# Bidirectional WKV and two mixture-of-experts layers on eight cores: far sums, first expert product transposed, output weighting and orders changed

**Profiler page.** How to read it: one execution, slowest core, us unless ns; L and a number is a source line. 1 busy time by engine, 2 the same in 40 slices (tenths; PEclk the granted TensorE clock), 3 DMA queues, 4 the chain that set the end, 5 groups by cost and what they waited for, 6 DMA issues and landing times.

```text
span 82.5 us, 813 instructions; the slowest of 8 cores (80.7 to 82.5 us)
## 1 busy us (share of the span) xinstructions
PE 67.1 (81%) x232; PEld 42.8 (52%) x232; DVE 53.4 (65%) x131; ACT 31.1 (38%) x59; POOL 21.9 (27%) x44
## 2 busy tenths in 40 slices
PE   4999910959999578791199999999997999999940
PEld 3778700548679475780194444545655435454400
DVE  1069999999999999999999999451159400000300
ACT  6065346796664530194495432200040502020020
POOL 5009754195037264120007520810000000000000
PEclk9999997555999999999955599999999999999998
DMA  0898899999999600000000000000000000000033
GB/s 5 239 240 215 234 228 298 315 342 348 280 205 338 274 34 0 0 0 0 0 0 0 0 0 0 0 0 0 0 0 4 0 0 0 8 0 0 0 127 127
DMA packets 3172, 7.96 MB, mean 97 GB/s; under 512 B 480, under 2 KB 480, under 8 KB 3168
## 3 DMA queue, kind: packets, MB, share of 16 engines
q1 hardware_dynamic: 3168, 7.91, 33.2%
HBM read 7.39 MB, written 0.52 MB: 96 GB/s over the span
## 4 chain that ended last, share of the span: by engine, by line
PE 47%; DVE 41%; issue 5%; ACT 3%; DVEq 0%; ACTq 0%
PE ps L711 18%; PE ps L738 17%; DVE far_state L245 10%; DVE f L241 9%; DVE f L255 6%; PE ps L618 5%; DVE eu L225 4%; PE ps L678 3%; PE ps L682 2%; PE ps L727 2%; DVE x L328 1%; DVE f L272 1%; PE ps L696 1%; DVE sig L339 1%; DVE euv L356 1%
## 5 line engine op out<-in xcount | busy, mean ns | idle before, releaser
L711 PE MATMUL ps<-wa,w 128*128 128x512 f32 x32 | 17.0, 676 | 0.0
L738 PE MATMUL ps<-wb,ht 128*128 128x512 f32 x32 | 14.3, 595 | 0.1
L618 PE MATMUL ps<-warm 128*128 128x256 f32 x28 | 10.4, 536 | 2.1 <-DVE warm L361 1.2
L255 DVE TENSOR_TENSOR_SCAN f<-ps,far_state,f 128x256 f32<-128x256 f32 x16 | 11.1, 728 | 0.2 <-ACT f L447 0.2
L241 DVE TENSOR_TENSOR_SCAN f<-ps,g 128x256 f32<-128x256 f32 x16 | 10.6, 665 | 0.0
L245 DVE TENSOR_TENSOR_SCAN far_state<-ps,g 128x256 f32<-128x256 f32 x16 | 10.5, 657 | 0.0
L711 PEld LDWEIGHTS ps<-wa,w 128*128 128x128 f32 x32 | 6.5, 218 | 6.5 <-issue 6.5
L618 PEld LDWEIGHTS ps<-warm 128*128 128x128 f32 x28 | 7.3, 274 | 4.1 <-DVE f L241 1.6
L738 PEld LDWEIGHTS ps<-wb,ht 128*128 128x128 f32 x32 | 5.8, 190 | 6.5 <-issue 6.2
L419 DVE COPY eu<-ps 128x512 f32<-128x512 f32 x1 | 0.7, 693 | 12.8 <-PE ps L738 12.8
L557 POOL TENSOR_TENSOR g<-g,k_all 128x256 f32<-128x256 f32 x8 | 5.9, 754 | 8.5 <-ACT g L441 8.5
(11 more groups left out here) (91 smaller groups left out, 86.9 us busy)
## 6 DMA issues: line engine op xcount, KB each, us to landing
wa<-wa_dram SPq DMA_DIRECT2D x4, 512.0 KB, 10.8
wb<-wb_dram SPq DMA_DIRECT2D x4, 512.0 KB, 16.7
w<-w_dram SPq DMA_DIRECT2D x4, 256.0 KB, 9.9
k_all<-k_dram SPq DMA_DIRECT2D x3, 256.0 KB, 6.4
x_sb<-x_dram SPq DMA_DIRECT2D x1, 512.0 KB, 8.2
out_dram<-eu SPq DMA_DIRECT2D x2, 256.0 KB, 2.1
k_all<-k_dram SPq DMA_DIRECT2D x1, 272.0 KB, 3.7
ga<-ga_dram SPq DMA_DIRECT2D x1, 272.0 KB, 8.5
```

The source lines that it names most:

```text
L255: V.tensor_tensor_scan(back, d, back, far_state[:, s % 2, a, 0:1], ALU.mult, ALU.add).then_inc(bwd_done, 1)
L618: MM(ps[:, bank, 0:256], warm[:, 0:P], warm[:], start=True, stop=True)
L711: mm = MM(h_ps[:, half, t, :], cond1[:, k, t * P:(t + 1) * P], wa[:, k, half * 512:(half + 1) * 512], start=k == 0, stop=k == CT - 1, skip ...
L738: mm = MM(y_ps[:, t, :], ht[:, q, part], wb[:, 2 * q + e, :], start=False, stop=q == PAIRS - 1 and e == 1, skip_group_check=True)
```

**Timings so far.**

| what | value |
| --- | --- |
| time, median of 3 runs | 90.42 us (90.25 to 91.02) |
| span of the profiled execution (slowest core, core 3) | 82.5 us |
| spans of the eight cores | 80.7 to 82.5 us |
| busy: TensorE, its weight loads | 67.1 us (81%), 42.8 us |
| busy: VectorE, ScalarE, GpSimd | 53.4 us (65%), 31.1 us (38%), 21.9 us (27%) |
| chain that ended last | TensorE 47%, VectorE 41%, issue 5%, ScalarE 3% |
| mean granted TensorE clock of core 3 | 0.913 |
| granted clock, 15 to 20 us and 40 to 45 us | 0.50 and 0.58 |
| stores of the output | 2 of 256 KB, 2.1 us from issue to landing |

**Task.**

```python
def bi_wkv(r, k, v, w, u, time_emb):            # called with k = v
    tf = sigmoid(sum(time_emb))
    decay = exp(-exp(w)) * (0.5 + 0.5 * tf)      # one per channel
    ek, ekv = exp(min(k, 30)), exp(min(k, 30)) * v
    df, nf = forward scans of ek, ekv            # a = a * decay + x_t
    db, nb = the same scans backward in time
    euk = exp(min(u + k, 30))
    return sigmoid(r) * (nf + nb - ekv + euk * v) / max(df + db - ek + euk, 1e-8) * (0.8 + 0.2 * tf)

def ffn0(x):   # 8 experts of rank 16, top 2 of softmax(x @ gate.T), weights normalised, times 16
    return x @ W.T + sum_e wmat[:, e] * (x @ A[e].T @ B[e].T)

def ffn1(x):   # 8 experts of rank 128, top 2 of softmax(x / norm(x) @ router_w), weights normalised
    return sum_e combine[:, e] * (x @ Wa[e] @ Wb[e])

x = x + ffn0(bi_wkv(x, k, k, w0, u0, cond))      # x, k: (4, 512, 512), float32
x = x + ffn1(bi_wkv(x, k, k, w1, u1, cond))
```

**Modification.**

- The far state is no longer scanned. For each unit ScalarE multiplies a ramp 0..255 by the logarithm of the decay, GpSimd adds the clamped k, ScalarE takes the exponential with a running sum (the denominator's state), and VectorE multiplies by k with a running sum (the numerator's state).
- TensorE adds the bonus for all four units of layer 0 instead of three.
- The top two are chosen with one MAX8 over padded logits in PSUM, MATCH_REPLACE and exponentials of all eight differences, without indices and one-hot rows.
- The first expert product puts the expert's hidden channels on the output partitions, 256 tokens in the columns, so that nothing is turned before the second product. x1 is turned by TensorE and copied by ScalarE to y_sb.
- The second product of every expert and token tile has a bank of its own out of six; VectorE multiplies it by the expert's weight and adds it to y_sb. The last one is split in halves, as is the last store.
- Loads are fewer and larger, a small one with the header goes through ScalarE's queue, and the order of the work on each engine is new. Separate buffers replace shared ones.

```diff
-PE_UNITS = CT - 1
...
+Y_BANKS = (4, 5, 0, 1, 2, 3)
+PE_UNITS = (0, 1, 2, 3)
+SB_UNITS = tuple(s for s in range(UNITS) if s not in PE_UNITS)
...
+            for h in range(2):
+                part = slice(h * 256, (h + 1) * 256)
+                sp.wait_ge(y_added, 2 * NE + h)
+                sp.dma_start(out_d[1][:, part], y_sb[:, 1, part]).then_inc(y_out, 16)
+            sp.wait_ge(y_out, 48)
...
+            def forward(s, a):
...
-                    forward = V.tensor_tensor_scan(f[:, s, a, :], d, g[:, ct, a, 0:NEAR], 0.0, ALU.mult, ALU.add)
...
-                    V.tensor_tensor_scan(far_state[:, s % 2, a, :][:, ::-1], d, g[:, ct, a, NEAR:][:, ::-1], 0.0,
-                                         ALU.mult, ALU.add).then_inc(far_done, 1)
...
+                V.tensor_tensor_scan(f[:, s, a, :], col(dec, s).broadcast_to([P, NEAR]), ek[:, ct, a, :], 0.0,
+                                     ALU.mult, ALU.add).then_inc(fwd_done, 1)
+            def far_values(s):
+                dve.wait_ge(far_e_done, s + 1)
+                V.scalar_tensor_tensor(ex[:, s, :], ex[:, s, :], 1.0, k_sb[:, s % CT, NEAR:], ALU.mult, ALU.mult,
+                                       accum_out=far[:, s, 1:2]).then_inc(far_v_done, 1)
+            def backward(s, a):
+                if a == 0:
+                    dve.wait_ge(scaled_done, s + 1)
+                    dve.wait_ge(far_e_done, s + 1)
+                else:
+                    dve.wait_ge(far_v_done, s + 1)
+                back = f[:, s, a, :][:, ::-1]
+                V.tensor_tensor_scan(back, col(dec, s).broadcast_to([P, NEAR]), back, far[:, s, a:a + 1],
+                                     ALU.mult, ALU.add).then_inc(bwd_done, 1)
...
+            def top2_front(l):
+                lg = router_ps if l else gate_ps
+                dve.wait_ge(logits_done, l + 1)
+                for t in range(TT):
+                    V.max(mx[:, l, t, :], lg[:, t, 0:PICK]).then_inc(max_done, 1)
+                dve.wait_ge(max_done, TT * (l + 1))
+                V.tensor_tensor(dl[:, l], lg[:, :, 0:NE], mx[:, l, :, 6:7].broadcast_to([P, TT, NE]), ALU.subtract
+                                ).then_inc(delta_done, 1)
+                V.tensor_tensor(d2[:, l], mx[:, l, :, 7], mx[:, l, :, 6], ALU.subtract).then_inc(second_done, 1)
+                if l == 1:
+                    dve.wait_ge(norms_done, 1)
+                    V.tensor_scalar(rn[:], ss_ps, NORM_MIN ** 2, None, ALU.max).then_inc(ssmax_done, 1)
+                for t in range(TT):
+                    V.match_replace(picked[:, l, t, :], mx[:, l, t, :], lg[:, t, 0:PICK], PICKED).then_inc(picked_done, 1)
+            def top2_back(l):
+                dve.wait_ge(e2_done, l + 1)
+                if l == 0:
+                    V.tensor_scalar(rec[:, l], d2[:, l], 1.0, 1.0 / ALPHA, ALU.add, ALU.mult).then_inc(den2_done, 1)
+                else:
+                    V.tensor_scalar(rec[:, l], d2[:, l], 1.0, None, ALU.add).then_inc(den2_done, 1)
+                dve.wait_ge(den2_done, l + 1)
+                V.reciprocal(rec[:, l], rec[:, l]).then_inc(rec_done, 1)
+                dve.wait_ge(de_done, l + 1)
+                dve.wait_ge(picked_done, TT * (l + 1))
...
+            def weigh_lora():
+                dve.wait_ge(cw_done, 1)
+                dve.wait_ge(rec_done, 1)
...
+            def add_output(n):
+                e, t = divmod(n, TT)
+                if n == 0:
+                    dve.wait_ge(cw_done, 3)
+                if n < TT:
+                    dve.wait_ge(y_set, t + 1)
+                else:
+                    dve.wait_ge(y_added, n - 1)
...
+                                           ALU.mult, ALU.add).then_inc(y_added, 1)
+                    return
+                for h in range(2):
+                    part = slice(h * 256, (h + 1) * 256)
+                    dve.wait_ge(y_done, n + 1 + h)
+                    V.scalar_tensor_tensor(y_sb[:, t, part], ps[:, Y_BANKS[(n + h) % 6], 0:256], cw[:, 1, t, e:e + 1],
+                                           y_sb[:, t, part], ALU.mult, ALU.add).then_inc(y_added, 1)
...
-            scans(4)
-            cut(5)
+            backward(3, 1)
+            forward(5, 0)
+            cut_bonus(5)
+            forward(5, 1)
             ratio(3)
-            condition0()
...
-            weigh(1)
-            weigh(2)
-            weigh(3)
-            dve.wait_ge(y_done, 1)
-            V.tensor_copy(y_sb[:, 0, :], y_ps[:, 0, :]).then_inc(y_read[0], 1)
...
+            def far_steps(s):
+                if s == 0:
+                    act.wait_ge(lnd_done, 1)
+                    act.wait_ge(steps_done, 1)
+                if s >= 2:
+                    act.wait_ge(ex_done, s - 1)
+                A(tl[:, s % 2, :], steps[:], ACT.Copy, scale=col(lnd, s)).then_inc(tl_done, 1)
+            def far_sum(s):
+                act.wait_ge(ex_done, s + 1)
+                A(ex[:, s, :], ex[:, s, :], ACT.Exp, accum_out=far[:, s, 0:1]).then_inc(far_e_done, 1)
             def scale(s):
-                act.wait_ge(fwd_done, s + 1)
...
+            def square_last():
+                act.wait_ge(cond1_done, CT)
+                A(sq[:, CT - 1, :], cond1[:, CT - 1, :], ACT.Square).then_inc(last_sq, 1)
+            def residual(t):
+                act.wait_ge(x1_turned, t + 1)
+                A(y_sb[:, t, :], ps[:, 4 + t, :], ACT.Copy).then_inc(y_set, 1)
+            def hidden_out(q):
+                act.wait_ge(hidden_done, q + 1)
+                A(ht[:, 2 * q:2 * q + 2, :].rearrange("p e t -> p (e t)"), ps[:, q, :], ACT.Copy).then_inc(ht_done, 1)
...
             gate_exp(0)
-            act.wait_ge(lora_turned, 1)
-            A(lora_t[:], turn0, ACT.Copy).then_inc(lora_read, 1)
+            bonus(5)
+            bonus(6)
+            far_sum(6)
             invert(4)
+            lora_out()
             nc.scalar.preload_act_table_set("sigmoid_and_others")
-            scale(5)
             sigmoid1(0)
             sigmoid1(1)
+            far_steps(7)
+            sigmoid1(2)
+            sigmoid1(3)
             nc.scalar.preload_act_table_set("natural_log_exp_and_others")
+            invert(5)
             scale(6)
-            invert(5)
+            far_sum(7)
             invert(6)
             scale(7)
...
+            def exponents(s):
+                pool.wait_ge(tl_done, s + 1)
+                pool.wait_ge(kc_done, s % CT + 1)
+                G.tensor_tensor(ex[:, s, :], tl[:, s % 2, :], kc[:, s % CT, NEAR:], ALU.add).then_inc(ex_done, 1)
...
             def residual(t):
-                pe.wait_ge(x1_done, 2)
+                pe.wait_ge(x1_done, CT)
                 for o in range(CT):
-                    MM(y_ps[:, t, o * P:(o + 1) * P], x1[:, o, t * P:(t + 1) * P], ident[:], start=o == 0,
-                       stop=False, skip_group_check=True)
-            def router(k, t):
-                mm = MM(router_ps[:, t, :], cond1[:, k, t * P:(t + 1) * P], wrouter[:, k, :],
-                        start=k == 0 and t == 0, stop=k == CT - 1, skip_group_check=True)
-                if k == CT - 1 and t == TT - 1:
+                    mm = nc.tensor.transpose(ps[:, 4 + t, o * P:(o + 1) * P], x1[:, o, t * P:(t + 1) * P], ident[:])
...
+            def hidden(k, some=range(NE)):
+                if k % 2 == 0:
+                    pe.wait_ge(wa_in[k // 2], 16)
+                for e in some:
+                    mm = MM(h_ps(e), wa[:, k, e * P:(e + 1) * P], cond1[:, k, :], start=k == 0 and e % 2 == 0,
+                            stop=k == CT - 1, skip_group_check=True)
+                    if k == CT - 1 and e % 2 == 1:
...
+            def output(n):
+                e, t = divmod(n, TT)
+                if t == 0 and e % 2 == 0:
+                    pe.wait_ge(ht_done, e // 2 + 1)
...
+                bank = Y_BANKS[n % 6]
+                if n < 6:
+                    if bank < 4:
+                        pe.wait_ge(ht_done, bank + 1)
+                    else:
+                        pe.wait_ge(y_set, bank - 3)
+                        pe.wait_ge(ssmax_done, 1)
+                else:
+                    pe.wait_ge(y_added, n - 5)
+                lhs = ht[:, e, t * P:(t + 1) * P]
+                if n < TT * NE - 1:
+                    MM(ps[:, bank, :], lhs, wb[:, e, :], start=True, stop=True).then_inc(y_done, 1)
+                    return
+                MM(ps[:, bank, 0:256], lhs, wb[:, e, 0:256], start=True, stop=True).then_inc(y_done, 1)
+                bank = Y_BANKS[(n + 1) % 6]
+                pe.wait_ge(y_added, n - 4)
...
+            gate(0)
             sums(2)
-            gate(0)
             dense(0)
             gate(1)
-            dense(1, (0, 1))
...
+            pe.wait_ge(cond1_done, 2)
+            router(1)
+            hidden(1)
+            pe.wait_ge(cond1_done, 3)
+            router(2)
+            hidden(2)
+            norms(last=False)
+            pe.wait_ge(cond1_done, 4)
+            router(3)
```

(246 more changed lines are left out.)

466 lines of the change are left out of this document (224 added, 242 removed).

**Effect.** The kernel now needs 18.3% less time.

| | before | after | ratio |
| --- | --- | --- | --- |
| time, us | 90.34 (89.45 to 91.02) | 73.66 (73.12 to 74.07) | 0.817 (95%: 0.809 to 0.826) |
| slowest span of the profiled execution, us | 82.5 | 71.8 | 0.870 |
| time of that execution, us | not known | 73.59 | |

The rows of the time and of the span disagree: the spans differ by 10.7 us, the times by 16.7.

The account below looks back on a forecast made before the run. VectorE until x1 at 40.85 us, then TensorE, were taken to set the end. Gains of 5 to 6.5 us (x1, condition tiles), 3 (end) and 0.5 to 1 (store), 10 of 90.4, gave 80.3 us, range 77.0 to 84.5.

Parts of the forecast that it names:

- the point of departure: Whole kernel: 10 us were to come off a time of 90.4 us.
- x1 at 36 instead of 40.85: Layer-0 output: with less VectorE work and an earlier start of the scans, x1 ready near 36 us instead of 40.85.
- The saving on VectorE ahead of x1: Far scans replaced by products and sums: about 6 us off VectorE, some 3 of it ahead of x1.
- The price of a far product: VectorE's far state: each of eight products with a running sum about 0.40 us, replacing scans of 0.58 us each.
- The first product costs the same and ends near 55.5: First expert product on TensorE: 256-column records cost nothing extra; its four tiles end near 55.5 us instead of 62.
- the earlier x1 and condition tiles: Stretch up to the end of the first expert product: 5 to 6.5 us of the total gain.
- 3 us less at the end, with VectorE keeping up: Output products: 32 records, 13.8 us, without weighting and turns between; VectorE's sixteen additions of about 0.65 us keep up.
- 0.5 to 1 us from a half-size last store: Kernel's end: halving the last store saves 0.5 to 1 us.
- ScalarE taking back the gain: ScalarE, nearly full ahead of x1: takes back 1 or 2 us; at worst scans wait, 92 us (slower by over 1%: 0.03).

**Why the prediction missed the time though the mechanism held.**

**What was measured.** The change took the kernel from 90.34 to 73.66 us, 16.7 us less; 80.3 us was forecast, with a range of 77.0 to 84.5. On a chip where the kernel before took 84.71 us, the kernel after took 73.91, 10.8 us less. On another, before took 89.68 and after 73.70.

**The main cause.** About two thirds, 10.8 us, are work and waits taken off the path: with the far scans put back into the kernel after, it took 79.24 instead of 73.91 us (5.3 us, 4.6 of them on cores at full clock: the far sums); with the new end alone, the profiled execution of the kernel before took 81.87 instead of 84.77 (2.9 us). The 2.6 us that remain are a difference. TensorE's half clock fits them: with 18 more warming matmuls in the kernel before, the three cores that kept full clock to the end had spans of 80.0 to 80.1 us, 2.4 under the 82.5 of its slowest core, and on a core at full clock up to 50 us the first turn of x1 (the output of layer 0) and the first hidden tile took 1.05 and 3.68 us instead of 2.08 and 5.60. No two of these parts were put back together, so that they simply add is arithmetic and not shown. The last third, 5 to 6 us, is another level of TensorE's clock, in the second half of the kernel before: in an execution of 89.15 us six cores were granted 0.81 from 50 to 52 us to the end, and core 3 (span 87.0) ended 5.0 us after core 7 (span 82.0), which stayed at 1.0 there. The kernel after showed no 0.81 in any profiled execution, and in all thirteen executions no core's mean clock was under 0.976.

**The step that failed: the point of departure.** The prediction took 10 us, worked out from the profiled execution with its span of 82.5 us, off the time of 90.4. But an execution with that span takes 84.8 us, 2.3 more than the span, as the kernel before did when it was measured again. The 7.9 us between 82.5 and 90.4 were left unasked; 5.6 of them belonged to executions of another kind. One of these was profiled on a second chip (89.15 us, slowest span 87.0) and showed the 0.81, of which the profile before shows nothing and which the kernel after didn't have on that same chip either. Those of 90.3 us have no profile of their own, and that they are the same is read from the time. 84.8 less 10 would have been 74.8, or 1.1 from the measured time; on the spans the forecast of 10 us stands against 10.7.

**x1 at 36 instead of 40.85: nearly, and by errors that cancel.** It came at 37.22. The saving on VectorE ahead of x1 was put at some 3 us, which is too low: 14 of the 16 far scans stood there, 8.1 us at 0.58, and six far products of 3.1 us in all took their place. Against it, the scans did begin at 6.00 us instead of 7.69, but three of the four k tiles had been merged in one load, which VectorE waited for from 7.26 to 9.03 us:

```profile
9.03 0.62 DVE L232 TENSOR_SCALAR eu<-k_all 128x256 f32<-128x256 f32 x2 [1.77 <-DMA k_all<-k_dram]
...
10.17 0.96 DVE L248 SCALAR_TENSOR_TENSOR ex<-ex,k_all 128x256 f32<-128x256 f32 x1
```

The page of the profile names that load in the chain, for 11% of the span. The price of a far product, put at 0.40 us, held for five of eight (0.40 to 0.41), with its running sum. Three took longer, 0.55, 0.95 and 0.96 us, each beside a product of GpSimd that itself took 0.90 or 0.91; two of them stood ahead of x1 and cost some 0.7 us. What slowed them wasn't tested.

**The first product costs the same and ends near 55.5: right, with a term unsaid.** It ended at 54.84, with 3.56 us for each tile. That is 6.9 us earlier than before, where the forecast gave the earlier x1 and condition tiles 5 to 6.5; x1 itself came 3.6 earlier. The rest lies in what the forecast assumed without saying so: full clock for the first tile (3.56 instead of 5.60 us), and the turn of x1, 2.08 us ahead of that tile before, now filling a wait behind it. TensorE waited 3.6 us for x1 before, and then ran at half clock; after, it waited 0.6 us at that place and kept full clock.

**3 us less at the end, with VectorE keeping up: right.** What ran from 62.40 to 79.38 us before, 17.0 us, took 13.65 after. From the start of the output products to the start of the last addition it took 13.65 us (54.84 to 68.49) against 13.8 forecast for the products; the first addition came at 57.3, while six banks took the products, and an addition took 0.75 us, not 0.65, still less than a product's 0.86.

**0.5 to 1 us from a half-size last store: not there.** A store of 128 KB took 2.0 us from issue to landing, one of 256 KB 2.1. From the end of the products to the end of the span it was 3.1 us before and 3.3 after.

**ScalarE taking back the gain: it didn't.** It was busy 37.5 us instead of 31.1, yet up to the last condition tile the waits of VectorE that the profile puts down to it add up to 1.2 us (0.2 before). A wait of 4.7 us for it came later, ahead of the expert weights, and cost nothing on the chain: it is why the first addition came at 57.3, which the six banks covered. What the profile calls issue, with no releaser, did grow on the chain, from 5% of 82.5 us to 11% of 71.8, some 3 us; whose it is stays open.

**What stays open.** Why the kernel before falls to 0.81 on some chips and after on none. More TensorE activity is not enough of an answer: 18 more warming matmuls brought it to the kernel before on a chip where that was otherwise free of it (89.80 against 84.77 us), nine more didn't in the profiled execution of the kernel after (74.88 against 73.91), on a chip where the kernel before was free of it too. The kernel after with far scans had it in its profiled execution on one chip and not on another. The kernel after never ran on the chip on which those two variants fell, so that it would stay free there isn't shown.

The Trainium skill, "TensorE: Matmul & The Clock Gate", Part 1, describes a peak-current limit at 13/16 of 2.4 GHz that lasts while the load does. The 0.81 here, and its lasting to the end, agree. It says that the limit takes the whole die; the execution of before had cores 4 and 5 at 0.81 and cores 6 and 7 of the same die at 1.0, and there the measurement decides.

**What to carry to other kernels.**

Compare a profiled span with the timed runs before subtracting from them: where the gap is larger than the 2 to 3 us that other executions show (here 7.9), the profile is of an execution that most aren't, and the gap itself may go or stay with the change. On the engine that sets the pace, trade a serial scan whose last value alone is used for a product with a running sum, even at the price of more work on two engines with room. Moving the weights behind the last matmul takes the routing, the weighting and the turns off the path, as long as one weighted addition is shorter than one product and enough banks cover its late start.

**What the runs showed that was not expected.**

- Pairs of cores, not dies, went to the 0.81 level together: cores 6 and 7 of one execution stayed at 1.0 (spans 82.5 and 82.0) beside six others at 0.81 (85.2 to 87.0); in the kernel after with far scans, 2, 3, 6 and 7 fell and 0, 1, 4 and 5 didn't.
- Warming matmuls can cost more than they save: with 18 of them the kernel before kept most of its half clock away, but had 0.81 from 26 us on in six of eight cores and was 5.0 us slower.
- The same kernel took 84.7 and 84.8 us on two chips and 89.7 on a third, within 3% on each.
- A product of 256 columns with a running sum took 0.40 to 0.41 us on VectorE in five cases of eight, the same as one without. The mean of 559 ns comes from three slower ones, each beside a product of GpSimd.
